# Products and t as plain fp32 matmuls in a batched self-attention kernel, with v swapped by GpSimd and transposed p copied by ScalarE

**Trace summary.** The page is one execution under the profiler, slowest core; times in us unless marked ns, Lnnn a source line. Parts: engine busy times, 40 slices in busy tenths (PEclk is TensorE's granted clock), DMA queues, the critical chain, the costliest instruction groups (busy, mean ns, idle before and its releaser), DMA issues.

```text
span 923.9 us, 35614 instructions
## 1 busy us (share of the span) xinstructions
PE 906.3 (98%) x12568; PEld 816.6 (88%) x12568; DVE 672.6 (73%) x1155; ACT 724.5 (78%) x1413; POOL 474.8 (51%) x518
## 2 busy tenths in 40 slices
PE   8799999999999999999999999999999999999996
PEld 7799989998998998999899898899989989899995
DVE  4477777777767777777777777777777777777764
ACT  5578878887887887788788788778878878887885
POOL 4355554554555555455455545545555554554551
PEclk9899999999999999999999999999999999999998
DMA  9798988988998898888889889889889988988835
GB/s 146 142 194 186 197 182 194 186 181 190 191 186 182 194 185 181 193 187 183 188 192 185 183 194 186 181 192 189 184 185 193 185 182 193 187 181 191 185 105 149
DMA packets 703128, 168.42 MB, mean 182 GB/s; under 512 B 538752, under 2 KB 703104, under 8 KB 703104
## 3 DMA queue, kind: packets, MB, share of 16 engines
q1 hardware_dynamic: 701616, 167.76, 86.5%
q10 hardware_dynamic: 1488, 0.33, 0.2%
HBM read 67.37 MB, written 67.11 MB: 146 GB/s over the span
## 4 chain that ended last, share of the span: by engine, by line
PE 96%; SPq 3%; DMA 1%; ACT 0%; issue 0%; DVE 0%
PE s_ps L252 15%; PE att_ps L269 14%; PE prod L234 13%; PE prod L239 13%; PE prod L235 13%; PE t_ps L221 9%; PE t_ps L223 6%; PE t_ps L222 6%; PE pt_ps L280 6%; SPq L154 2%; DMA v_swapped<-ev 1%; SPq L160 0%; SPq L171 0%; ACT y_out L356 0%; DVE y_pre L434 0%
## 5 line engine op out<-in xcount | busy, mean ns | idle before, releaser
L475 POOL TENSOR_TENSOR xt_lo<-xt,xt_hi 128x512 fp32r<-128x512 f32 x255 | 327.7, 1285 | 364.8 <-ACT xt_hi L331 364.8
L239 PE MATMUL prod<-w_hi,xt_lo 128*128 128x256 f32 x1024 | 288.8, 282 | 4.7 <-DMA v_swapped<-ev 4.7
L337 ACT COPY t_sb<-t_ps 128x512 f32<-128x512 f32 x256 | 150.4, 587 | 178.9 <-PE t_ps L223 178.9
L234 PE MATMUL prod<-w_hi,xt_hi 128*128 128x256 f32 x1024 | 289.4, 283 | 0.0
L235 PE MATMUL prod<-w_lo,xt_hi 128*128 128x256 f32 x1024 | 288.5, 282 | 0.0
L343 ACT COPY ev<-prod 128x512 f32<-128x512 f32 x512 | 275.7, 594 | 6.0 <-PE prod L239 5.5
L405 DVE TENSOR_REDUCE row_max<-s_ps 128x8 f32<-128x512 f32 x128 | 88.5, 692 | 217.5 <-PE s_ps L252 217.5
L234 PEld LDWEIGHTS prod<-w_hi,xt_hi 128*128 128x128 f32 x1024 | 193.8, 189 | 23.0 <-ACT ev L343 0.4
L235 PEld LDWEIGHTS prod<-w_lo,xt_hi 128*128 128x128 f32 x1024 | 194.0, 189 | 6.3
L239 PEld LDWEIGHTS prod<-w_hi,xt_lo 128*128 128x128 f32 x1024 | 194.5, 190 | 4.9 <-issue 4.9
L482 POOL TENSOR_TENSOR p_norm<-probs,row_inv 128x256 f32<-128x256 f32 x256 | 151.5, 612 | 73.2 <-DVE row_inv L422 73.2
(11 more groups left out here) (33 smaller groups left out, 871.7 us busy)
## 6 DMA issues: line engine op xcount, KB each, us to landing
out_dram<-y_out SPq DMA_DIRECT2D x128, 512.0 KB, 3.4
x_in<-in_r_x_dram SPq DMA_DIRECT2D x508, 128.0 KB, 3.0
v_swapped<-ev SPq DMA_DIRECT2D x256, 128.0 KB, 2.4
x_in<-in_r_x_dram SPq DMA_DIRECT2D x6, 64.0 KB, 2.9
x_in<-in_r_x_dram ACTq DMA_DIRECT2D x2, 64.0 KB, 2.3
w_in<-in_L_rec_Wk_dram ACTq DMA_DIRECT2D x1, 64.0 KB, 2.1
w_in<-in_L_rec_Wq_dram SPq DMA_DIRECT2D x1, 64.0 KB, 2.3
w_in<-in_L_rec_Wr_dram ACTq DMA_DIRECT2D x1, 64.0 KB, 2.8
```

Of the source, the lines that this page charges most:

```text
L234: pe.matmul(prod[:, h, e], xh, w_hi[:], start=True, stop=False)
L239: last = pe.matmul(prod[:, h, e], xl, w_hi[:], start=False, stop=True)
L475: pool.tensor_tensor(xt_lo[:, r, c], xt[:, r, c], xt_hi[:, r, c], ALU.subtract).then_inc(xt_lo_ready, 1)
```

**Starting point.**

| What | Value |
|---|---|
| time, median of 3 runs | 922.19 us (921.62 to 923.29) |
| profiled execution, its own time | 925.75 us |
| its span in the trace | 923.9 us |
| TensorE matmuls (PE) busy | 906.3 us, 98%, 12568 records |
| TensorE weight loads (PEld) busy | 816.6 us, 88% |
| VectorE (DVE) busy | 672.6 us, 73% |
| ScalarE (ACT) busy | 724.5 us, 78% |
| GpSimd (POOL) busy | 474.8 us, 51% |
| granted TensorE clock, mean | 0.993 |

**Reference program.**

```python
q, k, v, r = (einsum('bmd,de->bme', x, W) for W in (Wq, Wk, Wv, Wr))
scores = einsum('bme,bne->bmn', q, k)
alphas = softmax(scores, axis=2)
y = relu(r + einsum('bmn,bne->bme', alphas, v))
```

**Change tried.** G, x and [Wr Wv] are used as fp32 as they are: t and each product become one plain fp32 matmul, and the high and low parts, with the ScalarE and GpSimd work that makes them, are gone. t gets two PSUM buffers in place of one. The swap of v is made of four GpSimd copies a step, each of 64 partitions by 256 elements, instead of two DMA transfers. The copy of the transposed p from PSUM moves from VectorE to ScalarE.

```diff
@@ tensor
-                pe.matmul(t_ps[:], g_hi[:], xh, start=True, stop=False)
-                pe.matmul(t_ps[:], g_lo[:], xh, start=False, stop=False)
-                pe.matmul(t_ps[:], g_hi[:], xl, start=False, stop=True).then_inc(t_ready, 1)
+                pe.matmul(t_ps[:, c], g[:], xt[:, r, c], start=True, stop=True).then_inc(t_ready, 1)
...
-                        pe.matmul(prod[:, h, e], xh, w_hi[:], start=True, stop=False)
-                        pe.matmul(prod[:, h, e], xh, w_lo[:], start=False, stop=False)
...
-                        last = pe.matmul(prod[:, h, e], xl, w_hi[:], start=False, stop=True)
+                        last = pe.matmul(prod[:, h, e], xt[:, r, c, t * P:(t + 1) * P],
+                                         w_in[:, 2:4, :].rearrange("p a b -> p (a b)"), start=True, stop=True)
...
-                pe.wait_ge(v_moved[r], k * 32 + 32)
+                pe.wait_ge(v_moved, n * 4 + 4)
@@ sync
-                sp.wait_ge(prod_copied, n * 2 * C + 2 * C)
-                for e in range(2):
-                    sp.dma_start(v_swapped[e * M:(e + 1) * M, r].rearrange("p c h d -> p c (h d)"),
...
@@ scalar
-            def round_x(n, r, c):
...
-                act.copy(xt_hi[:, r, c], xt[:, r, c]).then_inc(xt_hi_ready, 1)
...
+            def copy_pt(n, r):
+                act.wait_ge(pt_ready, n + 1)
+                if past(n, 2):
+                    act.wait_ge(att_ready, n * 4 - 4)
+                act.copy(p_t[:, r % 2], pt_ps[:]).then_inc(pt_copied, 1)
...
                 if exists(n + 1):
                     copy_t(n + 1, (r + 1) % R, 0)
+                if exists(n) and past(n, 1):
+                    copy_prod(n, r, 0, 0)
...
                 if exists(n):
                     exponentials(n, r)
...
+                if exists(n) and past(n, 1):
+                    copy_prod(n, r, 0, 1)
...
                 if exists(n + 1):
                     copy_t(n + 1, (r + 1) % R, 1)
...
+                if exists(n - 1):
+                    copy_pt(n - 1, (r - 1) % R)
@@ vector
-                dve.tensor_copy(p_t[:, r % 2], pt_ps[:]).then_inc(pt_copied, 1)
@@ gpsimd
-                pool.tensor_tensor(xt_lo[:, r, c], xt[:, r, c], xt_hi[:, r, c], ALU.subtract).then_inc(xt_lo_ready, 1)
...
+            def swap_v(n, r, c):
+                pool.wait_ge(prod_copied, (n * C + c) * 2 + 2)
+                if c == 0:
+                    pool.wait_ge(p_ready, n + 1)
+                for e in range(2):
+                    if past(n, 1) or c or e:
+                        pool.wait_ge(v_moved, n * 4 + c * 2 + e)
+                    pool.sem_inc(v_awaited, 1)
+                    pool.tensor_copy(v_swapped[e * M:(e + 1) * M, r, c], ev[(1 - e) * M:(2 - e) * M, r, c, 1, e])                        .then_inc(v_moved, 1)
...
+                if exists(n - 1):
+                    swap_v(*at(n, k, r, -1)[::2], 1)
                 if exists(n):
                     normalise(n, r)
...
+                if exists(n):
+                    swap_v(n, r, 0)
```

More of the change, by code:

```diff
@@ L24, in recommender_self_attention @@
     fp32 = mybir.dt.float32
-    fp32r = mybir.dt.float32r
     ALU = mybir.AluOpType
@@ L58, in recommender_self_attention @@
         w_t = sb("w_t", [P, 2, D])
[L59 to L62, removed]
+        g = sb("g", [P, D])
         ident = sb("ident", [P, P])
@@ L66, in recommender_self_attention @@
         xt = sb("xt", [P, R, C, N])
-        xt_hi = sb("xt_hi", [P, R, C, N], fp32r)
-        xt_lo = sb("xt_lo", [P, R, C, N], fp32r)
         t_sb = sb("t_sb", [P, 2, C, N])
@@ L80, in recommender_self_attention @@
         y_out = sb("y_out", [P, R, C, 2, 2, D])
-        t_ps = ps("t_ps", [P, N])
+        t_ps = ps("t_ps", [P, C, N])
         prod = ps("prod", [P, 2, 2, 2 * D])
@@ L95, in recommender_self_attention @@
         g_ready = sem("g_ready")
[L96 to L99, removed]
+        g_copied = sem("g_copied")
         x_first = sem("x_first")
         x_loaded = [sem(f"x_loaded_{s}") for s in range(R)]
-        v_moved = [sem(f"v_moved_{s}") for s in range(R)]
+        v_awaited = sem("v_awaited")
+        v_moved = sem("v_moved")
         y_stored = [sem(f"y_stored_{s}") for s in range(R)]
         xt_ready = sem("xt_ready")
-        xt_hi_ready = sem("xt_hi_ready")
-        xt_lo_ready = sem("xt_lo_ready")
         t_ready = sem("t_ready")
@@ L165, in reload @@
                 load(n, r)
-            def swap_v(n, r):
-                sp.wait_ge(prod_copied, n * 2 * C + 2 * C)
-                for e in range(2):
-                    sp.dma_start(v_swapped[e * M:(e + 1) * M, r].rearrange("p c h d -> p c (h d)"),
-                                 ev[(1 - e) * M:(2 - e) * M, r, :, 1, e].rearrange("p c h d -> p c (h d)"))\
-                      .then_inc(v_moved[r], 16)
             def store(n, r):
@@ L182, in step @@
                     reload(n + 2 + R, (r + 2) % R)
-                if exists(n):
-                    swap_v(n, r)
                 if exists(n - 2):
@@ L210, in _ @@
             pe.wait_ge(w_t_copied, 1)
-            pe.matmul(t_ps[:, 0:D], w_t[:, 1, :], w_t[:, 0, :], start=True, stop=True).then_inc(g_ready, 1)
+            pe.matmul(t_ps[:, 0, 0:D], w_t[:, 1, :], w_t[:, 0, :], start=True, stop=True).then_inc(g_ready, 1)
             keep_warm(4)
             def project_t(n, r, c):
[L215 to L220, removed]
-                pe.matmul(t_ps[:], g_hi[:], xh, start=True, stop=False)
-                pe.matmul(t_ps[:], g_lo[:], xh, start=False, stop=False)
-                pe.matmul(t_ps[:], g_hi[:], xl, start=False, stop=True).then_inc(t_ready, 1)
+                pe.wait_ge(xt_ready, n * C + c + 1)
+                if past(n, 1):
+                    pe.wait_ge(t_copied, n * C + c - 1)
+                elif c == 0:
+                    pe.wait_ge(g_copied, 1)
+                pe.matmul(t_ps[:, c], g[:], xt[:, r, c], start=True, stop=True).then_inc(t_ready, 1)
             def product(n, r, c, quarters=None):
@@ L229, in product @@
                     elif h == 0:
-                        pe.wait_ge(w_lo_ready, 1)
+                        pe.wait_ge(rv_loaded, 32)
                     for e in range(2):
                         t = 2 * h + e
-                        xh, xl = xt_hi[:, r, c, t * P:(t + 1) * P], xt_lo[:, r, c, t * P:(t + 1) * P]
-                        pe.matmul(prod[:, h, e], xh, w_hi[:], start=True, stop=False)
-                        pe.matmul(prod[:, h, e], xh, w_lo[:], start=False, stop=False)
                         if quarters and t == T - 1:
                             quarters()
-                        last = pe.matmul(prod[:, h, e], xl, w_hi[:], start=False, stop=True)
+                        last = pe.matmul(prod[:, h, e], xt[:, r, c, t * P:(t + 1) * P],
+                                         w_in[:, 2:4, :].rearrange("p a b -> p (a b)"), start=True, stop=True)
                     last.then_inc(prod_ready, 1)
@@ L325, in _ @@
             act.copy(w_t[:], pt_ps[:, 0]).then_inc(w_t_copied, 1)
-            def round_x(n, r, c):
-                act.wait_ge(xt_ready, n * C + c + 1)
-                if past(n, R):
-                    act.wait_ge(prod_ready, ((n - R) * C + c) * 2 + 2)
-                act.copy(xt_hi[:, r, c], xt[:, r, c]).then_inc(xt_hi_ready, 1)
             def copy_t(n, r, c):
@@ L336, in copy_t @@
                     act.wait_ge(s_ready, n * 2 - 2)
-                act.copy(t_sb[:, r % 2, c], t_ps[:]).then_inc(t_copied, 1)
+                act.copy(t_sb[:, r % 2, c], t_ps[:, c]).then_inc(t_copied, 1)
             def copy_prod(n, r, c, h):
@@ L357, in rectify @@
                                y_pre[:, r % 2, c].rearrange("p e (h d) -> p e h d", h=2), ACT.Relu).then_inc(y_ready, 1)
-            round_x(0, 0, 0)
             act.wait_ge(g_ready, 1)
[L361 to L364, removed]
+            act.copy(g[:], t_ps[:, 0, 0:D]).then_inc(g_copied, 1)
             def step(n, k, r):
@@ L368, in step @@
                     copy_t(n + 1, (r + 1) % R, 0)
+                if exists(n) and past(n, 1):
+                    copy_prod(n, r, 0, 0)
+                elif not past(n, 0):
+                    copy_prod(0, 0, 0, 0)
                 if exists(n):
                     exponentials(n, r)
[L371 to L377, removed]
+                if exists(n) and past(n, 1):
+                    copy_prod(n, r, 0, 1)
+                elif not past(n, 0):
+                    copy_prod(0, 0, 0, 1)
                 if exists(n + 1):
                     copy_t(n + 1, (r + 1) % R, 1)
-                if exists(n + 2):
-                    round_x(n + 2, (r + 2) % R, 1)
+                if exists(n - 1):
+                    copy_pt(n - 1, (r - 1) % R)
                 if exists(n):
@@ L398, in transpose_x @@
                 if past(n, R):
-                    dve.wait_ge(xt_lo_ready, (n - R) * C + c + 1)
+                    dve.wait_ge(prod_ready, ((n - R) * C + c) * 2 + 2)
```

(24 more changed lines are left out.)

**Estimate beforehand.** The prediction took TensorE to bound the kernel. Longer products and t were to add 0.98 us a pair, times 128 pairs 125 us, to 923.9 us, giving 1047 us, 8 times in 10 between 1025 and 1078.

**Outcome.** New time over old: 1.1736, so slower.

The changed kernel takes 1082.31 us (1082.0 to 1082.7), against 921.98 us for the kernel before in the same comparison: 1.1736 times the time, 95% interval 1.1716 to 1.1757. It is 160 us slower. The prediction had the direction right, but 1082.31 us lies above its range, 1025 to 1078.

The account below looks back on a forecast made before the run.

Parts of the forecast that it names:

- The main cause: TensorE's matmuls of t and of the products: two plain fp32 records replace three fp32r, 1.2 to 1.33 times the time.
- The price of a record: On TensorE, a plain fp32 record was to cost 1.8 to 2 times an fp32r one, judged from the warm-up matmuls.
- strongest rival: On TensorE, full-width plain fp32 records stream as fast as fp32r ones: about 745 us in all; chance of faster 0.04.
- The products were to cost: TensorE's products: 16 plain records of 0.211 to 0.234 us, 3.38 to 3.75 us a pair, 0.56 to 0.93 more.
- t was to cost: TensorE's matmuls of t: 1.82 to 2.0 us a pair instead of 1.55, so 0.27 to 0.45 us more.
- the sum: Added time of TensorE's products and t, taken as 0.98 us a pair, times 128 pairs: 125 us.
- The forecast of 0.98 us a step: Added TensorE time a pair for products and t together, chosen because a record's fixed part shouldn't double.
- the copies that move to ScalarE and GpSimd matter only if those engines become the longest.: ScalarE gives up 158 us for some 76 of copies, GpSimd 328 for 313; neither was to become the limit.
- the DMA waits of the start stay.: At the kernel's start, waits for DMA were to remain after the change; no size given.

**Why the prediction fell short.**

**The main cause was as forecast.** The products and t were three fp32r records each and are now two plain fp32 records, and each of the two is longer. In the trace of before, an fp32r record of 256 columns follows the last at 0.119 us; after, a plain one at 0.216 us. So a product takes 0.432 us in place of 0.357. With the matmuls changed, but the p copy on VectorE and the swap by DMA as before, the kernel took 1039.1 us, 1.126 times the 922.84 us of the kernel before beside it: 116 of the 160 us. That run also has t's two buffers and ScalarE's new order of the other copies; what these are worth was not measured by itself. As the granted clock was 0.99 or more in both kernels, this is no matter of the clock.

"FP8 and Floating Point Precision" in the Trainium skill, section TensorE Precision Notes, says that true FP32 takes four passes through the array. The trace agrees in kind, if an fp32r record is taken as one pass: two plain records of 0.216 us are 3.6 times an fp32r record of 0.119 us.

**The price of a record was within its bounds.** The prediction took a plain record as 1.8 to 2 times an fp32r one, from the warm-up matmuls. It is 1.82 times (0.216 over 0.119), so its strongest rival, plain records as fast as fp32r ones, fell. Only the ratio carried over: an fp32r record of 512 columns took 0.43 us behind the warm-up and 0.23 in later steps. The products were to cost 0.56 to 0.93 us a step more and cost 0.60; t was to cost 0.27 to 0.45 more and cost 0.24, just under; the transposes took 0.08 more, which the sum didn't have. The forecast of 0.98 us a step stands against 0.92 where only the p copy is put back (a period of 7.92 us against 7.00). That it came so near is in part luck: products and t, the terms of the sum, make 0.84, and the transposes' 0.08, whose reason was not looked into, made up for some of it.

**The step that failed: "the copies that move to ScalarE and GpSimd matter only if those engines become the longest."** So the sum had nothing for the moved p copy, and it cost 0.40 us a step. ScalarE got less work (690.4 us against 724.5) and was never the longest; one copy in its order still set the time. TensorE waits, ahead of the last product of a step, for the copied p. VectorE had made that copy in time: in a step of before it ended at 470.91 us, 1.03 us ahead of that last record. On ScalarE it was put behind the copy of the second t, which itself waits for TensorE; so p came at 464.41 us in one step of the trace, and the first record of that last product, the seventh of eight in a row, due at 464.44, began at 464.75. With what follows, that costs 0.40 us a step, 8.32 against 7.92 us where VectorE makes the copy, and 128 of them are 51 us:

- With the copy put back on VectorE the kernel took 1030.88 us, 51.4 us less.
- With the copy left on ScalarE but ahead of the second t copy, 1030.14 us. So neither the engine nor its load is at fault, but the place in the order.
- With the copies alone moved and the products left in fp32r, 967.52 us, 44 us over the 923.68 of the kernel before beside it: 0.41 us more a step in the mean, some 52 us, less some 8 that the start gave back (see below). The matmuls' 116 us and these 44 make up the 160.

A matmul behind a wait also begins later than the wait ends. "TensorE: Matmul & The Clock Gate" in the Trainium skill, section "Step-by-step: what each phase is for", says that TensorE pulls weight loads ahead of matmuls in flight when their row groups do not conflict or the load goes to the background weight buffer. The trace agrees for the records with no wait between them, whose weights load during the record before; the weights of the record behind the wait were loaded only at 464.73 us, 0.32 us behind the end of the p copy.

**A second step that failed: "the DMA waits of the start stay."** They went. Before, the first swaps of v by DMA stood behind loads of x in SyncE's order (the first v was there to swap at 18.52 us, and the transfer was issued at 25.02): TensorE waited 4.7 and 1.8 us for them, and its clock was then granted at 0.50 for some 4 us. With GpSimd copying v there is no such transfer, and the changed kernel waits for v once, 1.0 us. With the matmuls changed and the p copy on VectorE, the kernel took 1030.88 us with the GpSimd swap and 1039.1 with the DMA swap, with the same 7.92 us a step: 8 us once, nearly all at the start.

**The sum as measured:** +0.92 us a step for the matmuls and the changes from one stage to the next, +0.40 for the late p, makes 1.32 us. Over 128 steps that is 169 us; less 8 at the start, 161, against 160 measured. The prediction had 125 us, without the 51 of the wait, and without the 8. Without the wait the kernel took 1030.88 us, inside the predicted range.

What makes up the time between the end of the p copy and the next weight load was not taken apart. It was 0.18 us in one of the unrolled steps at the start (p copied by 56.43, the next weights loaded at 56.61) and 0.32 us in the loop, where the waits take their counts from registers. The steps show it too: 8.19 us there (score bursts at 49.05 and 57.24) and 8.32 in the loop, while with the copy on VectorE both take 7.92. That the registers are the reason is only argued.

**What to carry to other kernels.**

A copy moved to an engine with time to spare must be judged by when it ends, not by how busy that engine is: look in the trace for what stands ahead of it in its new order, and for when the bottleneck engine asks for its result. When matmuls of one kind replace those of another, take the price of a record from any matmul of the new kind that the profile already has, warm-up ones too, but as a ratio to a record of the old kind beside it: the times of both were nearly twice as long there as in later steps, and the ratio held. A transfer that one engine issues behind prefetches can wait behind them at the start, even where in steady state it is free.

**What the runs showed of the hardware.**

The restart of TensorE behind a late wait costs more than the lateness of the data. In the changed kernel six records from 463.14 us on, at 0.216 us each, make 464.44, and the p copy that the seventh waits for ended at 464.41, 0.03 us ahead of that. But the weights of the seventh, which would have been loaded during the sixth, were loaded only at 464.73, and it began at 464.75, 0.31 us late. With the copy on VectorE p was there at 472.10 for a record due at 473.27, and no gap was left. A single wait of 4.7 us at the start of the kernel before was followed by some 4 us with the clock granted at 0.50, in which a score burst that takes 1.15 us took 1.98.
